# A subtracting product on TensorE and its copy on ScalarE change their places in the slot

## The chip, the cores and the metric

One Trainium2 chip, one core. The metric is the device time of one execution in microseconds. A profiled execution also gives a span, from its first to its last instruction.

## The reference

Input `x` is 64 graphs of 256 nodes with 256 features. A graph-attention layer adds its result to `x`; then a network of 30 steps runs over all 16,384 rows, and its result is added too. Cut to the steps, in which nearly all the time lies:

```python
def step(h, _):
    h = h + 0.01 * jnp.tanh(h)
    h = h * jax.nn.sigmoid(h)
    h = _layernorm(h, ln_w, ln_b)          # over the 256 features
    h = jnp.einsum('bsc,dc->bsd', h, W) + b  # 256 x 256
    return (h, None)
x, _ = jax.lax.scan(step, x, None, length=30)
```

## The kernel before

The first part of the program (some 660 us) is the graph layer; the change doesn't touch it. In the second part the rows are cut into units of 512 rows (four tiles of 128 rows by 256 features). Eight units make a batch, and there are four batches. A batch goes through its 30 steps with its state in SBUF; the units take turns, so unit number m of the stream is step m // 8 of one of the eight units. There are 960 of these turns (`SLOTS`). No planner orders the work: each engine has its own program, a loop over slots written by hand, and semaphores tie the programs together.

One turn of a unit is this chain of stages. ScalarE takes tanh (L630), GpSimd adds it to the state (L357), ScalarE takes Silu (L612). TensorE transposes the state with eight products of 128 columns against the identity (L501, "the transposes") into a pair of PSUM banks. ScalarE rounds all four tiles of this to the shorter `float32r` type, `g_hi` (L607, "the high copy"). The rest, `g_lo` = state − `g_hi`, is made in two ways: for tiles 0 to 2 VectorE subtracts (L792, `rest`), for tile 3 TensorE adds −1 times `g_hi` onto the transposed state in PSUM (L515, "the subtracting product") and ScalarE copies the difference out (L619, "the low copy"). Then TensorE multiplies: 24 products of 256 columns for a unit, `g_hi`·`w_hi`, `g_hi`·`w_lo` and `g_lo`·`w_hi` for each of four tiles and two blocks of features (L482, "the products", in `multiply`). VectorE takes the statistics of the layernorm from the state (L802), GpSimd makes the reciprocal root (L339, L343), and VectorE scales the products' sum, adds the constant and writes the next state (L812, or L825 in a batch's last step).

A slot of an engine holds these stages for different units, by the lags in `live(...)`. In slot j TensorE transposes unit j−2, multiplies unit j−4 and subtracts for unit j−2. ScalarE's slot j has the high copy of unit j−4, Silu of unit j−3, the low copy of unit j−4 and tanh of unit j. VectorE goes unit by unit: next state of u, `rest` of u+2, statistics of u+3. Semaphores that matter here: `f_tp` (transposes done), `f_hi` (high copy done, awaited by the subtracting product), `f_sub` (subtracting product done, awaited by the low copy), `f_lc` (low copy done, awaited by `rest`, by the products of the unit and, two units on, by the transposes), `f_lo` (`rest` done, awaited by the products and by the transposes two units on), `f_g` (Silu done, awaited by the transposes), `f_mm` (products done, awaited by L812).

At the start of every batch ScalarE also brings in the eight new units (`normalise`, L593, four instructions for a unit) ahead of tanh; these slots are called the boundary here.

Of the kernel before, what the change touches and what calls it, by code (L numbers as in the profile page):

```python
# [9 lines left out]
ACT = mybir.ActivationFunctionType  # L10
AX = mybir.AxisListType

P = 128
B, N, C = 64, 256, 256
HEADS, DH = 4, 64
NB = N // P
CB = C // P
# [14 lines left out]
UT = 4  # L32
# [9 lines left out]
DT = 3  # L42


def freed(eng, sem, count):

    if not (isinstance(count, int) and count <= 0):
        eng.wait_ge(sem, count)
# [19 lines left out]
def build(nc, x, adj, gnn_w, gnn_a, ln_w, ln_b, ffn_w, ffn_b, x1, out):  # L68
    ctx = ExitStack()
    with ctx:  # L70
        def sb(name, shape, dt=F32):
            return ctx.enter_context(nc.sbuf_tensor(name, shape, dt))

        def sem(name):
            return ctx.enter_context(nc.semaphore(name))
# [70 lines left out]
        GR = 4  # L146
# [3 lines left out]
        g_lo = sb("g_lo", [P, GR, UT, CB, P], F32R)  # L150
# [3 lines left out]
        ps = ctx.enter_context(nc.psum_tensor("ps", [P, 8, 512], F32))  # L154
# [59 lines left out]
        f_sub = sem("g_hi_subtracted")  # L214
        f_lc = sem("g_lo_copied")
        f_mm = sem("product_done")
# [162 lines left out]
        def _(pe):  # L379
# [17 lines left out]
            def slot(k, j, live):  # L397
# [58 lines left out]
                if live(-5) and j % 2 == 1:  # L456
# [9 lines left out]
                    last.then_inc(s_wh, 1)  # L466

            scan_slots(pe, HALVES, HBODY, (-6, -5, -3, -1, 2, 3), slot, peeled=2)

            def multiply(m0, m, tiles, blocks=range(CB)):  # L470

                q, r = 4 + (m % 2) * 2, m % GR
                if tiles[0] == 0:
                    pe.wait_ge(f_lo, m0 + m + 1)
                    pe.wait_ge(f_lc, m0 + m + 1)

                    if not (isinstance(m0, int) and m0 + m < 2):
                        pe.wait_ge(f_z, m0 + m - 1)
                parts = [(g, w, c) for c in blocks for g, w in ((g_hi, w_hi), (g_hi, w_lo), (g_lo, w_hi))]
                for t in tiles:  # L480
                    for n, (g, w, c) in enumerate(parts):
                        last = nc.tensor.matmul(ps[:, q + t // 2, t % 2 * C:(t % 2 + 1) * C],  # L482
                                                g[:, r, t, c], w[:, c], start=(c == 0 and n == 0),
                                                stop=(c == CB - 1 and n == len(parts) - 1),
                                                skip_group_check=len(blocks) < CB)
                return last

            def slot(k, j, live):
                m0 = k * UNITS
                if live(2):  # L490

                    m = j - 2
                    q = (m % 2) * 2
                    pe.wait_ge(f_g, m0 + m + 1)
                    freed(pe, f_lo, m0 + m - 1)
                    freed(pe, f_lc, m0 + m - 1)

                    for t in range(UT):
                        for c in range(CB):
                            col = (t % 2 * CB + c) * P  # L500
                            last = nc.tensor.matmul(ps[:, q + t // 2, col:col + P],  # L501
                                                    state[:, m % UNITS, t * C + c * P:t * C + (c + 1) * P],
                                                    ident[:], start=(t % 2 + c == 0), stop=True,
                                                    is_transpose=True, skip_group_check=True)
                    last.then_inc(f_tp, 1)
                if live(4):
                    multiply(m0, j - 4, range(UT // 2))
                    multiply(m0, j - 4, [UT // 2], blocks=[0])
                if live(2):

                    m = j - 2
                    q, r = (m % 2) * 2, m % GR
                    pe.wait_ge(f_hi, m0 + m + 1)
                    for t in range(DT, UT):
                        last = nc.tensor.matmul(ps[:, q + t // 2, t % 2 * C:(t % 2 + 1) * C], neg_ident[:],  # L515
                                                g_hi[:, r, t].rearrange("p c n -> p (c n)"), start=False,
                                                stop=True, skip_group_check=True)
                    last.then_inc(f_sub, 1)
                if live(4):
                    multiply(m0, j - 4, [UT // 2], blocks=range(1, CB))  # L520
                    multiply(m0, j - 4, range(UT // 2 + 1, UT)).then_inc(f_mm, 1)

            scan_slots(pe, SLOTS, UNITS, (2, 4), slot)


        @block.scalar
        def _(act):
            def slot(k, j, live):
# [44 lines left out]
                if live(5) and j % 2 == 1:  # L573
# [5 lines left out]
                    nc.scalar.activation(neg[:, r], att[:, g % GBODY], ACT.Exp).then_inc(s_ex, 1)  # L579

            scan_slots(act, HALVES, HBODY, (-6, -4, -3, 0, 2, 5), slot, peeled=2)

            def normalise(b, u):

                act.wait_ge(f_ld[b % 2][u], 16 * (b // 2 + 1))
                if b == 0:
                    act.wait_ge(f_sh, 1)
                else:
                    act.wait_ge(f_tp, (b * STEPS - 1) * UNITS + u + 1)
                    act.wait_ge(f_bn, (b * STEPS - 1) * UNITS + u + 1)  # L590
                for t in range(UT):
                    tile = (b * UNITS + u) * UT + t
                    last = nc.scalar.activation(state[:, u, t * C:(t + 1) * C],  # L593
                                                x1_sb[:, b % 2, u, t * C:(t + 1) * C], ACT.Identity,
                                                bias=x_shift[:, tile:tile + 1], scale=x_rstd[:, tile:tile + 1])
                last.then_inc(f_n, 1)
                act.wait_ge(f_n, b * UNITS + u + 1)

            def slot(k, j, live, batch=None):
                m0 = k * UNITS  # L600
                if live(4):

                    m = j - 4
                    q, r = (m % 2) * 2, m % GR
                    act.wait_ge(f_tp, m0 + m + 1)
                    freed(act, f_mm, m0 + m - GR + 1)
                    nc.scalar.activation(g_hi[:, r], ps[:, q:q + 2].rearrange("p b (t c n) -> p (b t) c n", t=2, c=CB),  # L607
                                         ACT.Copy).then_inc(f_hi, 1)
                if live(3):
                    m = j - 3  # L610
                    act.wait_ge(f_u, m0 + m + 1)
                    nc.scalar.activation(state[:, m % UNITS], state[:, m % UNITS], ACT.Silu,  # L612
                                         scale=1.0 / GAIN).then_inc(f_g, 1)
                if live(4):

                    m = j - 4
                    q, r = (m % 2) * 2, m % GR
                    act.wait_ge(f_sub, m0 + m + 1)
                    nc.scalar.activation(g_lo[:, r, DT:UT],  # L619
                                         ps[:, q + 1, DT % 2 * C:2 * C].rearrange("p (t c n) -> p t c n", c=CB,  # L620
                                                                                  n=P),
                                         ACT.Copy).then_inc(f_lc, 1)
                if live(0):
                    m = j
                    if batch is None:
                        act.wait_ge(f_z, m0 + m + 1 - UNITS)
                    else:
                        normalise(batch, m)
                    freed(act, f_u, m0 + m - TR + 1)
                    nc.scalar.activation(th[:, m % TR], state[:, m % UNITS], ACT.Tanh,  # L630
                                         scale=1.0 / GAIN).then_inc(f_t, 1)

            for b in range(BATCHES):
                first = b * STEPS
                for j in range(UNITS):
                    slot(first, j, lambda l, s=first * UNITS + j: s >= l, batch=b)
                with act.Fori(first + 1, first + STEPS) as k:
                    for j in range(UNITS):
                        slot(k, j, lambda l: True)
            for j in range(4):  # L640
                slot(BATCHES * STEPS, j, lambda l, j=j: l > j)


# [233 lines left out]
```

## Time and profile before

| | us |
|---|---|
| median of three runs (lowest, highest) | 4361.22 (4360.77, 4362.36) |
| the profiled execution's own time | 4361.73 |
| its span | 4359.9 |
| TensorE busy in the span | 4270.2 |
| VectorE busy | 4235.2 |
| ScalarE busy | 3730.0 |
| GpSimd busy | 3399.6 |

The engines work side by side, so the busy times don't add up. What matters is which of them never waits, slot by slot.

### The profile page before, as it was taken

The numbers are of one execution on the slowest core, as the hardware profiler recorded it, in microseconds if no ns is written. First come the engines' busy times: TensorE is split into PE (matmuls) and PEld (weight loads), VectorE is DVE, ScalarE is ACT, GpSimd is POOL, SyncE is SP. The second block draws the span as 40 slices with busy tenths as digits, with TensorE's granted clock in tenths as the row PEclk, the third lists the DMA queues.
The fourth block names the chain that finished last, engine by engine and source line by source line (L and its number), as shares of the span: only waits on it lengthen the run. The fifth ranks groups of instructions, "written<-read, shape, count | busy, mean of one in ns | idle before, by whom it ended". The sixth has DMA issues, their size and how long they took to land.

```text
span 4359.9 us, 105701 instructions
## 1 busy us (share of the span) xinstructions
PE 4270.2 (98%) x36300; PEld 4196.3 (96%) x36300; DVE 4235.2 (97%) x8731; ACT 3730.0 (86%) x5698; POOL 3399.6 (78%) x2464
## 2 busy tenths in 40 slices
PE   7999997999999999999999999999999999999999
PEld 6889887999999999999999999999999999999999
DVE  7999997999999989999999999999999899999999
ACT  6999998888888898888888888888888988888887
POOL 1222217998888889988888889988888899888887
PEclk9999998999999999999999999999999999999999
DMA  2222222000000020000000010000000100000001
GB/s 63 82 82 84 80 75 87 0 0 0 0 0 0 0 77 0 0 0 0 0 0 0 14 63 0 0 0 0 0 0 0 39 0 0 0 0 0 0 0 39
DMA packets 87707, 85.54 MB, mean 20 GB/s; under 512 B 4721, under 2 KB 87537, under 8 KB 87665
## 3 DMA queue, kind: packets, MB, share of 16 engines
q1 hardware_dynamic: 87664, 85.08, 6.2%
q8 instruction: 14, 0.23, 0.0%
q14 instruction: 29, 0.23, 0.0%
HBM read 51.51 MB, written 33.55 MB: 20 GB/s over the span
## 4 chain that ended last, share of the span: by engine, by line
PE 95%; ACT 3%; issue 1%; DVE 1%; DMA 0%; SPq 0%; POOL 0%; ACTq 0%; DVEq 0%; POOLq 0%
PE ps L482 60%; PE ps L501 19%; PE ps L429 5%; PE ps L464 3%; PE ps L515 2%; PE ps L406 2%; PE ps L417 2%; ACT state L593 1%; ACT g_hi L607 1%; PE ps L441 1%; PE ps L453 1%; ACT state L612 0%; ACT g_lo L619 0%; DVE x_sb L706 0%; ACT th L630 0%
## 5 line engine op out<-in xcount | busy, mean ns | idle before, releaser
L357 POOL TENSOR_TENSOR state<-state,th 128x1024 f32<-128x1024 f32 x960 | 2291.8, 2410 | 58.6 <-ACT th L630 58.6
L482 PE MATMUL ps<-w_hi,g_hi 128*128 128x256 f32 x7680 | 2228.6, 290 | 0.0
L482 PE MATMUL ps<-w_lo,g_hi 128*128 128x256 f32 x7680 | 2145.5, 279 | 0.0
L482 PE MATMUL ps<-w_hi,g_lo 128*128 128x256 f32 x7680 | 2143.4, 279 | 0.0
L812 DVE SCALAR_TENSOR_TENSOR state<-ps,rstd,c_bc 128x256 f32<-128x256 f32 x3712 | 1539.5, 477 | 36.0 <-PE ps L482 19.3
L482 PEld LDWEIGHTS ps<-w_hi,g_lo 128*128 128x128 f32 x7680 | 1452.9, 189 | 0.0
L607 ACT ACTIVATE g_hi<-ps 128x1024 fp32r<-128x1024 f32 x960 | 987.7, 1029 | 541.9 <-PE ps L501 541.9
L482 PEld LDWEIGHTS ps<-w_hi,g_hi 128*128 128x128 f32 x7680 | 1448.6, 189 | 0.0
L482 PEld LDWEIGHTS ps<-w_lo,g_hi 128*128 128x128 f32 x7680 | 1446.8, 188 | 0.0
L802 DVE BATCH_NORM_STATS2 st<-state 128x6 f32<-128x512 f32 x1920 | 1271.2, 704 | 15.2 <-ACT state L612 15.2
L501 PE MATMUL ps<-ident,state 128*128 128x128 f32 x7680 | 997.3, 273 | 24.1 <-ACT state L612 24.1
L630 ACT ACTIVATE th<-state 128x1024 f32<-128x1024 f32 x960 | 1018.5, 1061 | 1.0
L612 ACT ACTIVATE state<-state 128x1024 f32<-128x1024 f32 x960 | 1007.1, 1049 | 0.0
L792 DVE TENSOR_TENSOR g_lo<-ps,g_hi 128x768 fp32r<-128x768 f32 x960 | 909.7, 948 | 6.9 <-ACT g_lo L619 6.9
L501 PEld LDWEIGHTS ps<-ident,state 128*128 128x128 f32 x7680 | 862.4, 141 | 24.9 <-ACT state L612 24.9
L343 POOL TENSOR_TENSOR rstd<-ve,exponent 128x8 f32<-128x8 f32 x480 | 791.5, 1649 | 68.8 <-POOL ve L339 0.2
L619 ACT ACTIVATE g_lo<-ps 128x256 fp32r<-128x256 f32 x960 | 362.1, 377 | 0.8 <-PE ps L515 0.8
L339 POOL TENSOR_TENSOR ve<-st,eps_sum 128x8 f32<-128x8 f32 x480 | 99.9, 208 | 298.7 <-DVE st L802 288.2
L515 PE MATMUL ps<-g_hi,neg_ident 128*128 128x256 f32 x960 | 271.7, 283 | 33.1 <-ACT g_hi L607 33.1
L429 PE MATMUL ps<-state 128*128 128x64 f32 x2048 | 255.7, 278 | 1.9 <-DVE state L718 1.9
L429 PEld LDWEIGHTS ps<-state 128*128 128x128 f32 x2048 | 238.3, 191 | 18.7 <-ACT state L534 1.5
L543 ACT ACTIVATE x_sb<-x_sb,nmx 128x256 f32<-128x256 f32 x512 | 253.3, 508 | 2.4 <-DVE x_sb L730 2.4
(80 smaller groups left out, 2537.0 us busy)
## 6 DMA issues: line engine op xcount, KB each, us to landing
xin<-in_x SPq DMA_DIRECT2D x64, 256.0 KB, 2.7
xres<-in_x SPq DMA_DIRECT2D x64, 256.0 KB, 2.7
x_scratch<-xres SPq DMA_DIRECT2D x64, 256.0 KB, 2.2
x_sb<-x_scratch SPq DMA_DIRECT2D x32, 512.0 KB, 8.7
out<-x_sb SPq DMA_DIRECT2D x32, 512.0 KB, 3.0
gw<-in_L_gnn_W SPq DMA_DIRECT2D x1, 256.0 KB, 2.7
a_bc<-in_L_gnn_a SPq DMA_DIRECT2D x1, 256.0 KB, 4.3
adj_i<-in_adj SPq DMA_DIRECT2D x1, 256.0 KB, 4.5
```

Source lines behind the costliest of these rows:

```text
L343: nc.gpsimd.tensor_tensor(rstd[:, pair], ve[:, pair], exponent[:].rearrange("p (u t) -> p u t", t=UT), ALU.pow).then_inc(f_rs, 2)
L357: nc.gpsimd.tensor_tensor(state[:, j], state[:, j], th[:, j % TR], ALU.add).then_inc(f_u, 1)
L429: last = nc.tensor.matmul(ps_o[:, i * C + h * DH:i * C + (h + 1) * DH], ets[:, r, h, jb], wh[:, g4, jb, h * DH:(h + 1) * DH], start=(jb == ...
L482: last = nc.tensor.matmul(ps[:, q + t // 2, t % 2 * C:(t % 2 + 1) * C], g[:, r, t, c], w[:, c], start=(c == 0 and n == 0), stop=(c == CB - ...
L501: last = nc.tensor.matmul(ps[:, q + t // 2, col:col + P], state[:, m % UNITS, t * C + c * P:t * C + (c + 1) * P], ident[:], start=(t % 2 + ...
L607: nc.scalar.activation(g_hi[:, r], ps[:, q:q + 2].rearrange("p b (t c n) -> p (b t) c n", t=2, c=CB), ACT.Copy).then_inc(f_hi, 1)
L612: nc.scalar.activation(state[:, m % UNITS], state[:, m % UNITS], ACT.Silu, scale=1.0 / GAIN).then_inc(f_g, 1)
L619: nc.scalar.activation(g_lo[:, r, DT:UT], ps[:, q + 1, DT % 2 * C:2 * C].rearrange("p (t c n) -> p t c n", c=CB, n=P), ACT.Copy).then_inc( ...
L630: nc.scalar.activation(th[:, m % TR], state[:, m % UNITS], ACT.Tanh, scale=1.0 / GAIN).then_inc(f_t, 1)
L792: V.tensor_tensor(g_lo[:, r, 0:DT].rearrange("p t c n -> p (t c n)"), ps[:, q:q + 2].rearrange("p b n -> p (b n)")[:, 0:DT * C], g_hi[:, r ...
L802: last = V.bn_stats(st[:, u, t:t + 2].rearrange("p a b -> p (a b)"), state[:, u, t * C:(t + 2) * C].rearrange("p (t c) -> p c t", t=2))
L812: last = V.scalar_tensor_tensor(state[:, u, t * C:(t + 1) * C], ps[:, q + t // 2, t % 2 * C:(t % 2 + 1) * C], rstd[:, u, t:t + 1], c_bc[:] ...
```

## The change

The subtracting product of unit j−2 leaves its place in the middle of the slot's products and stands behind all of them. The products of a unit are then issued in one call. ScalarE's low copy of that unit goes from its place between Silu and tanh to the beginning of the next slot, ahead of the next high copy; the lag in its condition is 5 in place of 4, and the slots at the end are 5 in place of 4. No instruction is added or removed.

```diff
                 if live(4):
-                    multiply(m0, j - 4, range(UT // 2))
-                    multiply(m0, j - 4, [UT // 2], blocks=[0])
+                    multiply(m0, j - 4, range(UT)).then_inc(f_mm, 1)
                 if live(2):
                     m = j - 2
...
                     last.then_inc(f_sub, 1)
-                if live(4):
-                    multiply(m0, j - 4, [UT // 2], blocks=range(1, CB))
-                    multiply(m0, j - 4, range(UT // 2 + 1, UT)).then_inc(f_mm, 1)
```

```diff
             def slot(k, j, live, batch=None):
                 m0 = k * UNITS
+                if live(5):
+                    m = j - 5
+                    q, r = (m % 2) * 2, m % GR
+                    act.wait_ge(f_sub, m0 + m + 1)
+                    nc.scalar.activation(g_lo[:, r, DT:UT],
+                                         ps[:, q + 1, DT % 2 * C:2 * C].rearrange("p (t c n) -> p t c n", c=CB,
+                                                                                  n=P),
+                                         ACT.Copy).then_inc(f_lc, 1)
                 if live(4):
                     m = j - 4
...
                     nc.scalar.activation(state[:, m % UNITS], state[:, m % UNITS], ACT.Silu,
                                          scale=1.0 / GAIN).then_inc(f_g, 1)
-                if live(4):
-                    m = j - 4
-                    q, r = (m % 2) * 2, m % GR
-                    act.wait_ge(f_sub, m0 + m + 1)
-                    nc.scalar.activation(g_lo[:, r, DT:UT],
-                                         ps[:, q + 1, DT % 2 * C:2 * C].rearrange("p (t c n) -> p t c n", c=CB,
-                                                                                  n=P),
-                                         ACT.Copy).then_inc(f_lc, 1)
                 if live(0):
...
-            for j in range(4):
+            for j in range(5):
                 slot(BATCHES * STEPS, j, lambda l, j=j: l > j)
```

## Rows read from the trace of the kernel before

**Rows 1.** The page: busy time of each engine (us, share, instructions), and the last chain.

```profile
PE 4270.2 (98%) x36300; PEld 4196.3 (96%) x36300; DVE 4235.2 (97%) x8731; ACT 3730.0 (86%) x5698; POOL 3399.6 (78%) x2464
...
PE 95%; ACT 3%; issue 1%; DVE 1%; DMA 0%; SPq 0%; POOL 0%; ACTq 0%; DVEq 0%; POOLq 0%
```

**Rows 2.** Waits of 1700 to 2300 us: total us, times, longest.

```profile
ACT g_hi L607 <- PE ps L501: 91.9, 158, 0.7
POOL ve L339 <- DVE st L802: 48.9, 64, 0.8
```

**Rows 3.** Timeline of one slot, all engines: start us, us, what.

```profile
2450.70 1.04 PE L501 MATMUL ps<-ident,state 128*128 128x128 f32 x8
...
2451.49 0.36 PE L482 MATMUL ps<-w_hi,g_hi 128*128 128x256 f32 x1
...
2451.77 1.03 ACT L607 ACTIVATE g_hi<-ps 128x1024 fp32r<-128x1024 f32 x1 [0.50 <-PE ps L501]
...
2453.34 0.28 PE L515 MATMUL ps<-g_hi,neg_ident 128*128 128x256 f32 x1
...
2453.46 0.29 PE L482 MATMUL ps<-w_hi,g_hi 128*128 128x256 f32 x1
...
2453.66 0.39 ACT L619 ACTIVATE g_lo<-ps 128x256 fp32r<-128x256 f32 x1
...
2453.94 1.06 ACT L630 ACTIVATE th<-state 128x1024 f32<-128x1024 f32 x1
...
2454.38 0.28 PE L482 MATMUL ps<-w_hi,g_lo 128*128 128x256 f32 x1
...
2454.49 1.04 PE L501 MATMUL ps<-ident,state 128*128 128x128 f32 x8
...
2454.69 1.66 DVE L812 SCALAR_TENSOR_TENSOR state<-ps,rstd,c_bc 128x256 f32<-128x256 f32 x4
...
2455.57 1.03 ACT L607 ACTIVATE g_hi<-ps 128x1024 fp32r<-128x1024 f32 x1 [0.57 <-PE ps L501]
...
2456.27 0.95 DVE L792 TENSOR_TENSOR g_lo<-ps,g_hi 128x768 fp32r<-128x768 f32 x1
```

**Rows 4.** Waits of the whole span.

```profile
PE ps L515 <- ACT g_hi L607: 33.1, 28, 2.3
```

**Rows 5.** Timeline of ScalarE over one boundary.

```profile
1578.32 1.03 ACT L607 ACTIVATE g_hi<-ps 128x1024 fp32r<-128x1024 f32 x1 [0.58 <-PE ps L501]
...
1619.85 1.00 ACT L607 ACTIVATE g_hi<-ps 128x1024 fp32r<-128x1024 f32 x1
1620.75 1.05 ACT L612 ACTIVATE state<-state 128x1024 f32<-128x1024 f32 x1
...
1623.31 1.03 ACT L607 ACTIVATE g_hi<-ps 128x1024 fp32r<-128x1024 f32 x1 [0.29 <-PE ps L501]
```

**Rows 6.** Timeline of TensorE at the end of that boundary.

```profile
1620.90 0.39 PE L515 MATMUL ps<-g_hi,neg_ident 128*128 128x256 f32 x1 [1.17 <-ACT g_hi L607]
...
1622.16 1.04 PE L501 MATMUL ps<-ident,state 128*128 128x128 f32 x8
```

**Rows 7.** Timeline at the end of the first batch's filling, ScalarE and TensorE.

```profile
701.87 1.05 ACT L612 ACTIVATE state<-state 128x1024 f32<-128x1024 f32 x1
...
703.31 1.04 PE L501 MATMUL ps<-ident,state 128*128 128x128 f32 x8
```

**Rows 8.** Busy time by stretch, with TensorE's granted clock (PEclk, share of 2.4 GHz).

```profile
677.00:692.00 15.00, 9.67 (x43) 8.29 (x44) 5.65 (x8) 14.90 (x24) 8.09 (x6) 0.53 0.75 239
...
1578.32:1623.31 44.99, 36.08 (x300) 34.50 (x299) 33.69 (x65) 44.44 (x68) 30.91 (x22) 1.00 0.52 172
...
1630.00:2480.00 850.00, 850.00 (x7416) 850.00 (x7415) 846.00 (x1574) 719.26 (x899) 763.25 (x481) 1.00 0.00 0
```

**Rows 9.** The page's costliest groups: busy us, mean ns of one, idle before.

```profile
L482 PE MATMUL ps<-w_hi,g_hi 128*128 128x256 f32 x7680 | 2228.6, 290 | 0.0
L482 PE MATMUL ps<-w_lo,g_hi 128*128 128x256 f32 x7680 | 2145.5, 279 | 0.0
```

## The prediction

> **What bounds the kernel now.** I read the page first, then the waits of a stretch inside a batch, then one slot in order of time, then a boundary. The page puts three engines near full, TensorE at 98% and VectorE at 97%, and the last chain runs over TensorE for 95% of the span [rows 1]. Busy shares alone don't say which of two full engines leads, so I looked at who waits for whom. Between 1700 and 2300 us only two rows remain: ScalarE's high copy waits for the transposes, 91.9 us in 158 slots, and GpSimd waits for statistics. No row of TensorE is among them [rows 2]. The reader is to see that inside a batch the subtracting product already finds its high copy done: the copy starts at 2451.77, lasts 1.03, ends at 2452.80, and the product starts at 2453.34, so 0.54 us are to spare [rows 3]. TensorE is never idle for 850 us on end, and its 7416 products there, at 33 for a slot (8 transposes, 24 products, 1 subtracting), are 224.7 slots of 3.78 us [rows 8]. That is the pace. VectorE follows closely, busy 846 of these 850 us [rows 8], and L812 starts at 2454.69, just behind the last product's end at 2454.38 + 0.28 = 2454.66 [rows 3].
>
> Where then does TensorE wait at this product? In the whole span 33.1 us, 28 times [rows 4]; with none of it inside a batch, it belongs to the boundaries and the first filling. In the boundary shown, ScalarE's high copy waits for TensorE at 1578.32 and next at 1623.31; in the nine slots between, ScalarE doesn't wait at all until 0.29 us at the very end [rows 5]. Nine slots at TensorE's pace are 34.0 us; these took 44.99. So ScalarE sets the pace there, at (1619.85 − 1578.32) / 8 = 5.19 us a slot, and TensorE's wait of 1.17 us for the high copy [rows 6] is where its spare time shows.
>
> **The change part by part.** No instruction comes or goes, so all that can change is order, waits and the cost of switching.
>
> *Inside a batch, the wait.* It is satisfied before the change, by 0.54 us, so moving it gains nothing: 0 us of the 928 slots at TensorE's pace (960 less four times eight).
>
> *Inside a batch, the new place of the low copy.* The subtracting product takes the last product's place, start 2454.38 and end 2454.66. The copy now starts 0.04 behind its product (2453.34 + 0.28 = 2453.62, copy at 2453.66), so at 2454.70, and with 0.39 it ends at 2455.09 [rows 3]. Behind it on ScalarE stands the next high copy, which waits for the transposes until 2455.57: 0.48 us to spare, because the copy fills the idle time of 0.57 that stood there [rows 3]. Tanh moves up into the copy's old place, from 2453.94 to about 2453.66, and ends as the copy becomes ready. On VectorE `rest` awaits the copy at 2456.27, or 0.11 sooner because `f_mm` now comes one product earlier: at least 1.07 us to spare. `rest` done at 2456.27 + 0.95 = 2457.22 is awaited by the transposes two slots on, at about 2458.27 (2454.49 and 3.78): 1.05 more. So this costs 0; it would cost only beyond 0.48 us on ScalarE or 1.07 on VectorE.
>
> *Inside a batch, the switching.* The subtracting product stands between two products now, and the next one takes 0.29 in place of 0.28 [rows 3]. A group row bounds this better. The `g_hi`·`w_hi` products mean 290 ns against 279 for those with `w_lo` [rows 9]; 8 to a slot, that is 88 ns extra per slot. The first one behind the transposes takes 0.36 against 0.279, which is 0.081 (up to 0.086 with rounding) [rows 3, 9]. So 0.002 to 0.007 is left for the product behind the subtracting one; rounding the other way, down to −0.003. I take 0.002, the lower row, since the larger share is the transposes': 928 × 0.002 = 1.9 us gained, between a loss of 2.8 and a gain of 6.5. In the new place it hands over to the transposes. No row shows that pair. The nearest is a product handing over to the transposes, 2454.38 to 2454.49, 0.11, no more than between products [rows 3], and the subtracting product, like the product that stands there now, is of `float32r` operands; so 0. The bounds are −0.003 and +0.01 a slot, the resolution of these times: 2.8 us gained to 9.3 lost. The far row is the opposite switch, the 0.08 behind the transposes; it is a rival below.
>
> *At the boundaries.* TensorE is no longer stopped in mid-slot. But right behind the high copy ScalarE does Silu, and the next transposes wait for that. Silu ends at 1620.75 + 1.05 = 1621.80 [rows 5]; the gap from a ScalarE end to the TensorE start it releases is 0.05 (high copy end 1620.85, subtracting product 1620.90 [rows 5, 6]), so the transposes can start at 1621.85. They start now at 1622.16 [rows 6], behind the nine products that were held up. So the wait doesn't go, it divides. The stage before released its transposes 5.19 us earlier, at 1616.66; with 3.78 − 0.12 of work the subtracting product could follow at 1620.32, waits until 1620.90, and then the transposes wait until 1621.85. ScalarE carries the same instructions in these slots and leads as before, so the rate of 5.19 stays. What can be had is the end of the boundary: transposes 0.31 earlier, and the high copy behind them at 1622.16 + 1.15 − 0.31, 1623.00, just as ScalarE becomes free (1623.31 − 0.29 = 1623.02). Gain 0.29 for each of three boundaries. At the end of the first filling Silu ends at 702.92, so 702.97 in place of 703.31 [rows 7], 0.34. Together 3 × 0.29 + 0.34 = 1.2 us. On VectorE `rest` will wait for the late low copy in these slots, some 5.19 − 3.78 = 1.4 us each, in place of its wait for the products; that is idle time it has.
>
> *The clock there.* TensorE is granted its full level, 2.4 GHz, through the boundary, though it waits in each slot (1.00, busy 36.08 of 44.99); in the first filling, after the long idle time, it is granted 0.53 on the mean, so mostly the 1.2 GHz level [rows 8]. The waits after the change are as long in sum and shorter singly, so I count 0. The Trainium skill, "TensorE: Matmul & The Clock Gate", Part 1, says that activity releases the clock and idleness throttles it again; by the trace's 1.00 this adds nothing here, and were it to bite it would be the third rival.
>
> Sum: 1.2 + 1.9 = 3.1 us less. The profiled execution's own time is 4361.73 (1.83 over its span), so 4358.6 on its scale. It lies 0.51 above the median of the runs, 4361.22; from that the forecast is 4358.1, and I say 4358.
>
> **The rivals.**
>
> *First, faster: the wait vanishes.* If all 33.1 us went [rows 4], the time would be 4328. Against it: ScalarE has no idle time in those slots to give back [rows 5]. It decides only if the transposes were not held by Silu.
>
> *Second, slower: the switch.* If the pair subtracting product and transposes costs what transposes and product cost, 0.08 a slot, that is 928 × 0.08 = 74 us, 4432. It counts as slower from 0.013 a slot on (8.7 + 3.1 us over 928 slots). For it: the array does show one dear switch in each slot. Against it: the switch in that direction, behind a product, shows 0.11 [rows 3].
>
> *Third, slower: the clock falls* in the boundaries, because the waits now stand on both sides of the subtracting product. At 1.2 GHz a slot's work is at most 2 × 3.78 = 7.56; nine slots then take up to 68 us in place of 45, 23 more, three times, 69 in all: up to 4427. The granted 1.00 speaks against it.
>
> *Fourth, slower: the low copy comes late* for the high copy or `rest`. Each 0.1 us beyond the margins of 0.48 and 1.07 costs every slot 0.1, so 93 us. Only if the copy's release took ten times the 0.04 shown.
>
> *The change does nothing that shows* is nearly my forecast.
>
> **How the numbers follow.** A measurement of this kernel can tell about 0.2%, 8.7 us, from no change, so within 4352.5 and 4369.9 is the same. The forecast with its bounds has 0.78: gains of 1.2 + 6.5 + 2.8 = 10.5 at one end (4350.7), and a loss of 2.8 + 9.3 − 1.2 = 10.9 at the other (4372.1). The first rival has 0.04, the second 0.06, the third 0.01, the fourth 0.03. The 0.08 that is left lies at and beyond the forecast's ends: 0.06 on the faster side, where its bound already passes 4352.5, and 0.02 on the slower. Faster: 0.04 + 0.06 = 0.10. Slower: 0.06 + 0.01 + 0.03 + 0.02 = 0.12. The same: 0.78. The range is 4351 to 4369, the ends of the forecast drawn in a little at the top, where a full unit of resolution in every slot is unlikely.
>
> **What would show it.** Slots of 3.78 us inside a batch, without a wait of TensorE; a low copy that starts some 0.9 us before the high copy in ScalarE's former idle time; that idle time, 0.57, gone before the low copy but for some 0.48 before the high one. At the boundaries waits of TensorE for Silu at L501 beside a smaller rest at L515, high copies still 5.19 us apart, and VectorE's wait at L792 for the low copy. I am wrong if the transposes start later behind the subtracting product than behind a product, if the rows of L515's wait disappear without new ones at L501, or if the granted clock falls.

## The result: 46 us faster, and the profile after

The changed kernel took 4314.89 us in the median (4313.13 to 4316.51), the kernel before beside it 4361.35 (4360.77 to 4362.36): a ratio of 0.9893, interval 0.9881 to 0.9905. The forecast was 4358, its range ended at 4351. The gain is 46.5 us where 3 were foretold.

The page after, first the engines' busy times, then the last chain:

```profile
PE 4231.1 (98%) x36300; PEld 4153.1 (96%) x36300; DVE 4206.0 (97%) x8731; ACT 3748.8 (87%) x5698; POOL 3396.3 (79%) x2464
...
PE 95%; ACT 3%; issue 1%; DVE 1%; DMA 0%; SPq 0%; ACTq 0%; POOL 0%; DVEq 0%; POOLq 0%
```

TensorE has the same instructions as in [rows 1] and 39 us less of busy time; the chain lies on it as before. Inside a batch the waits are still those of two other engines (1700 to 2300 us):

```profile
ACT g_hi L612 <- PE ps L501: 82.2, 161, 0.6
POOL ve L339 <- DVE st L798: 43.5, 60, 0.7
```

TensorE has no row, as in [rows 2]. So no wait was removed there, and yet the slots are shorter. Busy time by stretch, one boundary and then the inside of a batch:

```profile
1568.74:1613.43 44.69, 37.95 (x300) 34.97 (x299) 33.64 (x64) 44.40 (x68) 31.00 (x22) 1.00 0.53 174
1630.00:2440.00 810.00, 810.00 (x7162) 810.00 (x7161) 810.00 (x1520) 699.28 (x869) 736.02 (x466) 1.00 0.00 0
```

Inside, TensorE's 7162 instructions are 217.0 slots of 33 in 810 us, 3.732 us each; before it was 3.782 [rows 8]. That is 0.050 for each of 928 slots, 46.4 us: nearly the whole gain. The granted clock is 1.00 in both, so it isn't the clock. The boundary took 44.69 in place of 44.99.

Where in the slot the time went is seen in the chain of one stretch (start us, us, what). Before:

```profile
2000.66 0.87 PE ps L501 x8
2001.53 1.72 PE ps L482 x15
2003.25 0.11 PE ps L515
2003.36 1.06 PE ps L482 x9
2004.43 0.87 PE ps L501 x8
2005.30 1.77 PE ps L482 x15
2007.07 0.12 PE ps L515
2007.19 1.03 PE ps L482 x9
```

And after:

```profile
2000.80 0.87 PE ps L501 x8
2001.67 2.74 PE ps L482 x24
2004.41 0.12 PE ps L514
2004.53 0.87 PE ps L501 x8
2005.40 2.74 PE ps L482 x24
```

The transposes take 0.87 in both, the subtracting product 0.11 to 0.12 in both. The 24 products are what differs: 1.72 + 1.06 = 2.78 and 1.77 + 1.03 = 2.80 before, 2.74 after. Read the before column down: one slot has its first 15 products short and its last 9 long (1.06 / 9 = 118 ns), the next has the first 15 long (1.77 / 15 = 118) and the last 9 short. In the records of the trace the products follow each other at one of two pitches (the time from one start to the next), about 113.4 ns ("fast") and about 117.8 ns ("slow"). Each time the subtracting product passes, the pitch changes from one to the other; the transposes hand it on to the next slot. The durations show the same two levels; the rows of one line are its instructions with least, median and greatest ns, 1630 to 2430 us. Before:

```profile
L482 PE MATMUL ps<-w_lo,g_hi x1691: 276/281/283, 1630.7 to 2429.7; 128*128 128x256 f32 x188
```

After:

```profile
L482 PE MATMUL ps<-w_lo,g_hi x1715: 276/276/283, 1630.0 to 2429.6; 128*128 128x256 f32 x191
```

What changed is the share of slow products: the median product is a slow one before and a fast one after.

### The profile page after: what moved, and what is told of

Its sections match the earlier page's. It is cut to its first block, busy times and chain, and to the rows that moved or that the text cites. A ratio compares the mean times of both kernels' runs of the same rounds, so it can differ in the third digit from the quotient of the medians.

```text
span 4314.7 us, 105817 instructions
## 1 busy us (share of the span) xinstructions
PE 4231.1 (98%) x36300; PEld 4153.1 (96%) x36300; DVE 4206.0 (97%) x8731; ACT 3748.8 (87%) x5698; POOL 3396.3 (79%) x2464
## 4 chain that ended last, share of the span: by engine, by line
PE 95%; ACT 3%; issue 1%; DVE 1%; DMA 0%; SPq 0%; ACTq 0%; POOL 0%; DVEq 0%; POOLq 0%
PE ps L482 59%; PE ps L501 19%; PE ps L429 6%; PE ps L464 3%; PE ps L514 3%; PE ps L406 3%; PE ps L417 2%; ACT state L589 1%; ACT state L617 1%; PE ps L441 1%; PE ps L453 1%; ACT g_hi L612 1%; ACT g_lo L602 0%; DVE x_sb L702 0%; DMA lnb<-in_L_ffn_ln_b 0%
## 5 line engine op out<-in xcount | busy, mean ns | idle before, releaser
L808 DVE SCALAR_TENSOR_TENSOR state<-ps,rstd,c_bc 128x256 f32<-128x256 f32 x3712 | 1539.8, 478 | 0.0
L501 PE MATMUL ps<-ident,state 128*128 128x128 f32 x7680 | 999.3, 273 | 39.8 <-ACT state L617 39.8
L626 ACT ACTIVATE th<-state 128x1024 f32<-128x1024 f32 x960 | 1007.2, 1049 | 1.0
L501 PEld LDWEIGHTS ps<-ident,state 128*128 128x128 f32 x7680 | 863.0, 141 | 45.6 <-ACT state L617 40.0
```

The costliest lines, as they stand in the source:

```text
L501: last = nc.tensor.matmul(ps[:, q + t // 2, col:col + P], state[:, m % UNITS, t * C + c * P:t * C + (c + 1) * P], ident[:], start=(t % 2 + ...
L808: last = V.scalar_tensor_tensor(state[:, u, t * C:(t + 1) * C], ps[:, q + t // 2, t % 2 * C:(t % 2 + 1) * C], rstd[:, u, t:t + 1], c_bc[:] ...
```

## The experiments

In these kernels `multiply(m0, m, a, b)` issues products a to b−1 of the 24 of a unit, in the order of before; so `0, 15` and `15, 24` around the subtracting product are the kernel before. Theory A, on which the first expectations rest, says that the subtracting product flips the pitch of the products behind it and that the transposes hand the level on. Slots are worked out from a window of 1630 to 2430 us as above, or from the chain.

### The order on TensorE alone, and on ScalarE alone

e1 is the kernel before with TensorE's new order only:

```diff
-                    multiply(m0, j - 4, range(UT // 2))
-                    multiply(m0, j - 4, [UT // 2], blocks=[0])
+                    last = multiply(m0, j - 4, 0, 24)
+                    last.then_inc(f_mm, 1)
...
-                if live(4):
-                    multiply(m0, j - 4, [UT // 2], blocks=range(1, CB))
-                    multiply(m0, j - 4, range(UT // 2 + 1, UT)).then_inc(f_mm, 1)
```

e2 is the changed kernel with TensorE's old order, so that ScalarE's alone is new:

```diff
-                    multiply(m0, j - 4, range(UT)).then_inc(f_mm, 1)
+                    last = multiply(m0, j - 4, 0, 15)
...
+                if live(4):
+                    multiply(m0, j - 4, 15, 24).then_inc(f_mm, 1)
```

> The change's first half alone: the subtracting product behind all products of the slot, the low copy in its old place between Silu and tanh. Theory A (two levels of the product stream): in the trace before, products follow each other after 113.5 or 117.8 ns, the level flips at the subtracting product and is kept over transposes that follow a product; with the subtracting product in front of the transposes every slot runs at 113.5. Then TensorE's order alone brings it: 4313 to 4319 us, slots of 3.73 us. Theory B (the low copy's place on ScalarE is what helps): near the kernel before, 4355 to 4363 us. ScalarE will wait for the low copy until the slot's end, which delays its high copy by some 0.4 us; the high copy has 1.5 us to spare now.

> The change's second half alone: the low copy at the beginning of ScalarE's next slot, the subtracting product in its old place after 15 of 24 products. Theory A: the stream still flips in every slot, 4358 to 4363 us, slots of 3.77 and 3.79 us in turn. Theory B: 4313 to 4325 us.

Measured: e1 4317.75, ratio 0.9899 (0.9883 to 0.9916); e2 4361.09, ratio 1.0001 (0.9991 to 1.001). TensorE's order alone brings all but some 3 us, ScalarE's alone nothing. In e1 ScalarE waits at its low copy in every slot, as the timeline of ScalarE over one slot shows:

```profile
2451.29 0.38 ACT L617 ACTIVATE g_lo<-ps 128x256 fp32r<-128x256 f32 x1 [0.54 <-PE ps L516]
2451.57 1.05 ACT L628 ACTIVATE th<-state 128x1024 f32<-128x1024 f32 x1
2452.52 1.02 ACT L605 ACTIVATE g_hi<-ps 128x1024 fp32r<-128x1024 f32 x1
```

That wait of 0.54 replaces the one at the high copy and costs nothing, since ScalarE has as much to spare. The move of the low copy is no part of the gain.

### Other places for the subtracting product

The subtracting product stands behind 23 products (e3, shown), 21 (e5) or 12 (e6); ScalarE's order is the new one in e3 and e5, the old one in e6:

```diff
-                    multiply(m0, j - 4, range(UT)).then_inc(f_mm, 1)
+                    last = multiply(m0, j - 4, 0, 23)
...
+                if live(4):
+                    multiply(m0, j - 4, 23, 24).then_inc(f_mm, 1)
```

e4, from the kernel before, has two products of 128 columns in the old place:

```diff
-                        last = nc.tensor.matmul(ps[:, q + t // 2, t % 2 * C:(t % 2 + 1) * C], neg_ident[:],
-                                                g_hi[:, r, t].rearrange("p c n -> p (c n)"), start=False,
+                        for c in range(CB):
+                            col = (t % 2 * CB + c) * P
+                            last = nc.tensor.matmul(ps[:, q + t // 2, col:col + P], neg_ident[:],
+                                                    g_hi[:, r, t, c], start=False,
...
```

e9, from the changed kernel, has the old place in one slot of eight:

```diff
+                cut = 15 if j % UNITS == 3 else 24
...
-                    multiply(m0, j - 4, range(UT)).then_inc(f_mm, 1)
+                    last = multiply(m0, j - 4, 0, cut)
...
+                if live(4) and cut < 24:
+                    multiply(m0, j - 4, cut, 24).then_inc(f_mm, 1)
```

> Both halves of the change, but the subtracting product stands before the slot's last product, after 23 of 24. Theory A: the level flips there and the transposes behind that one product keep it, so whole slots alternate between 113.5 and 117.8 ns; the full gain is lost: 4355 to 4363 us. If instead the gain grows with the distance that the subtracting product is moved (9 products bring 46 us, so 8 bring 41): about 4320 us.

> The kernel before, with the subtracting product split into two of 128 columns, in the old place after 15 products. Theory A with a flip at each of them: they cancel, the level is the same before and behind them and in all slots. One instruction more for each slot, some 0.11 us, or 102 us over 928 slots: at the fast level 4315 + 102, some 4417 us (4510 if all slots keep the slow one). Without a cancelling (the pair flips as one does): 4361 + 102, some 4463 us.

> Both halves of the change, but three products stand behind the subtracting product (it comes after 21 of 24). In the trace before the stream needs about three products to go from one level to the other behind it (115, 118, 120, 117 ns). Theory A, mended after the run with one product left: the subtracting product pushes the stream from the fast level to the slow one, transposes that come before it has settled bring it back to fast, transposes behind a settled slow stream keep it slow. With three left it is about settled, so slots alternate and the time is 4355 to 4363 us; if it isn't, 4313 to 4318 us and all slots of 3.73. A gain that grows evenly with the distance moved would give 6/9 of 46, about 4330 us.

> The kernel before with the subtracting product three products earlier, after 12 of 24, low copy in its old place. Theory A: the level still flips once in each slot, and over two slots as many products run slow as before (one slot's 12 and the next one's 12): 4358 to 4364 us. A gain that grows with the distance in the other direction as well would make it 15 us slower, 4376.

> The changed kernel, but in one slot of eight the subtracting product stands after 15 of 24 products again. Theory A (the level of the product stream keeps itself up until something disturbs it): from that slot on the stream stays at 117.8 ns for all slots until the next such slot flips it back, so half of all products are slow: 4352 to 4363 us, stretches of eight slots of 3.83 and 3.73 us. Theory L (the cost is local to the slot in which the subtracting product stands between products): 4315 + 46/8, 4319 to 4323 us.

Measured: e3 4314.4, ratio 0.9891 (0.9875 to 0.9908); e4 4464.22, 1.0237 (1.022 to 1.0254); e5 4375.34, 1.0031 (1.0019 to 1.0042); e6 4376.13, 1.0035 (1.0023 to 1.0048); e9 4328.61, 0.9925 (0.9908 to 0.9941).

e3 is against theory A in its simple form. With one product behind the subtracting one the slots are all fast, though a flip carried over the transposes should have made every second one slow. e5, with three products left behind, repeats slow, slow, fast. Its chain:

```profile
2000.85 2.48 PE ps L484 x21
...
2004.68 2.48 PE ps L484 x21
...
2008.50 2.40 PE ps L484 x21
```

The extra is 0.08 us for 21 products in two slots of three, 0.053 a slot, about the 0.050 of before; the three products behind it take 0.35 to 0.36 in every slot, where three at the shorter pitch would take 0.34, and that makes the 14 us by which it is slower than before. None of its three expectations was met. So the place matters, but not by a simple rule that these runs could give.

e6 measures something else. Its slots are irregular, 3.74 to 3.88, but its products are nearly all fast (median 276 ns from 1630 to 2430 us), although the subtracting product with its old operands stands among them. What it loses lies mostly at the subtracting product: in half of the slots the next product starts 0.12 us behind it, in the other half 0.20. One slot of the second kind (PEld is the load of the stationary operand into TensorE):

```profile
2017.12 1.03 ACT L606 ACTIVATE g_hi<-ps 128x1024 fp32r<-128x1024 f32 x1 [0.64 <-PE ps L502]
2018.20 0.19 PEld L515 LDWEIGHTS ps<-g_hi,neg_ident 128*128 128x128 f32 x1
2018.22 0.37 PE L515 MATMUL ps<-g_hi,neg_ident 128*128 128x256 f32 x1
```

The high copy ends at 2018.15 and the load starts 0.05 behind it. So it does in all of the 211 slots recorded there but one (0.07); in the kernel before the load starts some 0.3 us or more behind the copy's end. Three products earlier, the subtracting product meets the high copy's end, and its weight load waits in every slot, though no row of the waits shows it. That its time agrees with the 4376 of a gain that grows with the distance is chance: by the same rule e5 should have come to 4330.

e4 shows that two halves don't cancel each other: the halves take 0.17 in place of 0.12, the nine products behind them 1.10 to 1.11 in place of 1.03 to 1.06, 0.11 a slot together, or 102 us in 928 slots, which is the 103 measured. Its slots still alternate, with 1.77 and 1.72 for the first 15 products.

e9 puts one subtracting product in its old place among seven at the end, and so shows what one costs (chain; the slot with the split, and the one behind it):

```profile
2017.97 0.87 PE ps L502 x8
2018.85 1.72 PE ps L484 x15
2020.57 0.11 PE ps L518
2020.68 1.06 PE ps L484 x9
2021.74 0.87 PE ps L502 x8
2022.62 2.83 PE ps L484 x24
2025.45 0.12 PE ps L518
2025.57 0.87 PE ps L502 x8
2026.44 2.74 PE ps L484 x24
```

The slot takes 3.77 (2017.97 to 2021.74), the next one 3.83, all its 24 products slow (2.83), and then the stream is fast again. By the finer times of the trace, 3.772 + 3.821 − 2 × 3.733 = 0.127 in each group of eight slots, 14.7 us in 116 groups; 4328.61 − 4314.89 is 13.7. This is the flip and its carrying over, seen alone: the transposes do hand the level on to the next slot. Behind that slot the stream is fast again, and what brings it back isn't shown. So both expectations missed: theory A let the stream stay slow until the next such slot (4352 to 4363), and a cost in that slot alone would have been 4319 to 4323.

### What in the subtracting product does it

e7, e10 and e11 are the kernel before with other operands of the subtracting product, which stays in its place and writes where it did. They leave out the subtraction for tile 3, so their results are not the layer's. e7:

```diff
-                        last = nc.tensor.matmul(ps[:, q + t // 2, t % 2 * C:(t % 2 + 1) * C], neg_ident[:],
-                                                g_hi[:, r, t].rearrange("p c n -> p (c n)"), start=False,
+                        last = nc.tensor.matmul(ps[:, q + t // 2, t % 2 * C:(t % 2 + 1) * C], g_hi[:, r, t, 0],
+                                                w_hi[:, 0], start=False,
...
```

e10, and below it e11:

```diff
-                                                g_hi[:, r, t].rearrange("p c n -> p (c n)"), start=False,
+                                                w_hi[:, 0], start=False,
...
```

```diff
-                        last = nc.tensor.matmul(ps[:, q + t // 2, t % 2 * C:(t % 2 + 1) * C], neg_ident[:],
+                        last = nc.tensor.matmul(ps[:, q + t // 2, t % 2 * C:(t % 2 + 1) * C], w_lo[:, 0, 0:P],
...
```

e8 is the changed kernel, where VectorE's next state also waits for the subtracting product:

```diff
+                dve.wait_ge(f_sub, m0 + m + 3)
...
```

> The kernel before with an ordinary product (stationary g_hi, moving w_hi) in the place of the subtracting one, so tile 3's rest is not subtracted and the result is changed. If it is the 25th instruction in the run of products that flips the level (whichever operands it has): 4358 to 4364 us, slots of 3.77 and 3.79 in turn. If it is the exchange of operands (stationary minus identity, moving g_hi): no flip, all slots alike, 4313 to 4318 us at the fast level, 4405 at the slow one.

> The kernel before, in the old place after 15 products, with minus identity stationary as in the subtracting product but w_hi moving as in the products (so tile 3's rest is not subtracted and the result is changed). With an ordinary product there all slots were fast, 4308.6 us. If the stationary operand is what disturbs the stream: 4358 to 4364 us, flips. If it is the moving operand: 4306 to 4312 us, no flips.

> The counterpart: in the old place, g_hi moving as in the subtracting product, a block of w_lo stationary (result changed likewise). If the moving operand disturbs the stream: 4358 to 4364 us, flips. If the stationary one, minus identity, does: 4306 to 4312 us.

> The changed kernel, but VectorE's next state waits for the subtracting product too, so it is released one product later, as before the change. Theory C (the gain comes from VectorE being released earlier, since it is busy 99.5% of the time before): 4355 to 4363 us. Theory A: TensorE keeps 3.73 us a slot, 4314 to 4320 us, a little more if VectorE then sets the pace.

Measured: e7 4308.6, ratio 0.9878 (0.9862 to 0.9895); e10 4345.56, 0.9963 (0.9949 to 0.9977); e11 4361.72, 1.0 (0.9991 to 1.001); e8 4315.33, 0.9894 (0.9877 to 0.991).

The first operand in the code stays in the array (stationary), the second moves through it. In e7 both operands are those of an ordinary product, and a 25th product in the old place disturbs nothing: all 24 are fast. With `g_hi` moving against a block of `w_lo` (e11) the alternation is exactly that of before. With the minus-identity stationary and `w_hi` moving (e10) there is a third pattern: in every slot the first 15 fast (1.72), the last 9 slow (1.06). Both expectations for e10 missed. So it is neither a 25th instruction nor the place in PSUM that it writes; it is what this product reads. The minus-identity isn't needed for the alternation (e11), but with `g_hi` not moving it makes slow products too (e10), so neither operand alone decides. Since the values differ as well in these three, they can't tell values from addresses; the runs of the next part can.

e8 tests whether VectorE, released earlier or later by TensorE, sets the pitch. Three executions took 4314.43 to 4315.99, so no. The fourth, the profiled one, took 4335.0, and shows something else. Its busy time by stretch, in the first batch and in the third:

```profile
900.00:1500.00 600.00, 600.00 (x5177) 600.00 (x5176) 590.42 (x1100) 515.03 (x628) 521.98 (x320) 1.00 0.00 0
2600.00:3300.00 700.00, 700.00 (x6190) 700.00 (x6190) 700.00 (x1313) 604.63 (x751) 634.64 (x400) 1.00 0.00 0
```

The first batch ran at 600 × 33 / 5177 = 3.825 a slot, the others at 3.732, in one execution of one program with the same clock. All its products were slow until the next boundary. So with the subtracting product at the end either level can keep itself up, though in e9 slow products lasted for one slot only; 232 slots at 0.093 are 21.6 us for such a batch.

### The same program with buffers elsewhere in SBUF

e12, from the kernel before, drops an unused buffer, so that all buffers behind it, `state`, `th`, `g_hi` and `g_lo` among them, lie 704 bytes lower:

```diff
-        spare = sb("spare", [P, 176])
```

e13, from the kernel before, moves the minus-identity alone; e14 is the same with 16 in place of 112; e15 makes e13's edit on the changed kernel, and e16 is the changed kernel again:

```diff
-        neg_ident = sb("neg_ident", [P, P], F32R)
+        neg_old = sb("neg_old", [P, P], F32R)
...
+        neg_pad = sb("neg_pad", [P, 112])
+        neg_ident = sb("neg_ident", [P, P], F32R)
```

> The kernel before without the unused 704 bytes per partition that lie between the weights and the state buffers, so state, tanh, g_hi and g_lo lie 704 bytes lower. Theory D (the two levels are a meeting of the weight load's and the product's reads at certain addresses): another level or share of slow products, a change of over 10 us either way. Theory A without addresses: 4358 to 4364 us, the same flips.

> The order of the kernel before, with the subtracting product in the middle of the slot; only the minus-identity lies elsewhere in SBUF, 210,304 bytes per partition higher, so that it stands to g_hi (modulo 1024 bytes) as the weights stand to g_hi and g_lo in the products: 64 bytes, in place of 704. Theory D (what disturbs the stream of products is how the subtracting product's two operands lie to each other): the slots come to 3.73 us without any change of order, 4306 to 4318. Rival E (a product whose operands are g_hi as the weights and a small matrix as the moving side disturbs wherever they lie): slots of 3.772 and 3.795 as before, 4358 to 4364.

> The control for the one above: the order before, the minus-identity moved nearly as far (384 bytes less), so that its distance to g_hi modulo 1024 bytes is 704 as before. Theory D: 4358 to 4364, no change. If the place of the matrix itself decides and not its distance, this run goes the way of the one above: 4306 to 4318 for both.

> The changed kernel with the minus-identity moved to the distance of 64 bytes: the version that may beat both. Theory D: the subtracting product behind all products disturbs nothing now (4315), so what is left is at most the one flip at the end of the slot: 4306 to 4316. Rival E: 4313 to 4317, as the changed kernel.

> The changed kernel itself on the same chip as the three above, to compare with them: 4313 to 4317 by every theory; up to 4336 in an execution whose first batch stays at the slow level, as one was seen to do.

Measured: e12 4410.59, ratio 1.0112 (1.0095 to 1.0129); e13 4333.0, 0.9935 (0.9922 to 0.9948); e14 4361.11, 1.0 (0.9991 to 1.0008); e15 4399.88, 1.0079 (1.0063 to 1.0094); e16 4314.18, 0.9891 (0.9877 to 0.9905).

No instruction and no value differs in e12 to e14 from the kernel before, only addresses. e12 is 49 us slower, and its products are mostly slow, and of more than two lengths:

```profile
L481 PE MATMUL ps<-w_lo,g_hi x1666: 274/281/287, 1630.2 to 2429.9; 128*128 128x256 f32 x186
```

e13 is 28 us faster than before with the order of before. Its chain:

```profile
2002.08 0.87 PE ps L503 x8
2002.95 1.72 PE ps L484 x15
2004.67 0.12 PE ps L517
2004.79 1.04 PE ps L484 x9
2005.83 0.87 PE ps L503 x8
2006.71 1.72 PE ps L484 x15
```

No slot has 1.77 any more: the flip is gone, and the slots are all 3.75 (2002.08 to 2005.83). The subtracting product still costs 0.02 more there than at the end of the slot, so the expected 4306 to 4318 was missed by 15. Rival E, no effect of the place, is refuted; e14, moved almost as far but with the distance to `g_hi` modulo 1024 bytes unchanged, alternates as before and is no faster, so it isn't the moving as such.

e15 fell on the far side of both theories: 4400. Its rows, instructions of a line from 1630 to 2430 us:

```profile
L484 PE MATMUL ps<-w_lo,g_hi x1670: 281/281/281, 1629.8 to 2429.9; 128*128 128x256 f32 x186
```

And its busy time in the last batch:

```profile
3500.00:4200.00 700.00, 700.00 (x6039) 700.00 (x6038) 688.89 (x1282) 600.80 (x733) 623.74 (x398) 1.00 0.00 0
```

Every product is slow, 700 × 33 / 6039 = 3.825 a slot, in all four batches: the level of e8's first batch. Four batches at 21.6 us on top of 4314 are 4400, what was measured. One of its six executions took 4377.48, 22 less than the others, as much as one batch at the fast level; it was not profiled. The changed kernel's own addresses gave the fast level in 11 of the 12 batches profiled (its own, e8, e16). So the level that a batch settles at goes with an address here, and a place that is good in the middle of the slot is bad at its end. Beside e13 this says more: the very order that gains 46 us with the minus-identity in its first place costs 67 us with it in the second (4399.88 against 4333.0). The gain belongs to the order and these addresses together.

No kernel that computes the whole is faster than the changed one (4314.89, and 4314.18 in e16); e3 is its equal.

## Why the prediction was wrong, step by step

*What bounds the kernel:* right. TensorE sets the pace and doesn't wait inside a batch. But the pace of 3.78 was taken as what its work costs, where it was a mean over slots of two lengths, and in each some products at a slower pitch.

*The wait inside a batch, 0:* right; there was none to remove.

*The low copy's new place, 0:* right. One slot after, all engines:

```profile
2452.13 0.28 PE L482 MATMUL ps<-w_hi,g_lo 128*128 128x256 f32 x1
2452.25 0.28 PE L514 MATMUL ps<-g_hi,neg_ident 128*128 128x256 f32 x1
2452.37 1.04 PE L501 MATMUL ps<-ident,state 128*128 128x128 f32 x8
2452.45 1.66 DVE L808 SCALAR_TENSOR_TENSOR state<-ps,rstd,c_bc 128x256 f32<-128x256 f32 x4
2452.61 0.36 ACT L602 ACTIVATE g_lo<-ps 128x256 fp32r<-128x256 f32 x1
...
2453.52 1.03 ACT L612 ACTIVATE g_hi<-ps 128x1024 fp32r<-128x1024 f32 x1 [0.55 <-PE ps L501]
```

The copy starts 0.08 behind its product's end (0.04 were taken) and 0.55 are left before the high copy; 0.48 were foretold. L808 still starts 0.04 behind the last product's end, so VectorE, now busy all of the 810 us, still follows TensorE.

*The switching, a gain of 1.9 us, between a loss of 12.1 and a gain of 9.3:* this step failed. It asked what the one product next to the subtracting one costs, and read it from that product's duration (0.29 against 0.28 [rows 3]) and from the means of the groups (290 against 279 [rows 9]). The difference of the groups is indeed the transposes' doing: after the change it is still 288 against 277. But all three groups fell by 2 ns, and it isn't the neighbour that pays, it is every product up to the next subtracting one. Measured, the term is 0.050 a slot, 46.4 us; the forecast's far end was 0.007 + 0.003. The bound was made of rows that stand next to the moved instruction, and the effect lies in all the others. That the result fell below the range is therefore no stretch of the priced term but another effect, which the sum didn't hold. The hint was in the kernel before: 15 products in 1.72 us in one slot and in 1.77 in the next, in the chain above. That the same 15 instructions, without a wait, have two lengths needs a cause, and none was asked for. Of the signs named beforehand, slots that stay at 3.78 us failed to show, and none of the three signs of being wrong looked at the products' pitch. The new place itself was rightly priced: subtracting product to transposes is 0.12, a product to the subtracting one 0.12.

*The boundaries, 0.29 each:* right, 44.99 − 44.69 = 0.30. The wait divides as foretold (TensorE at one slot of a boundary):

```profile
1606.10 0.38 PE L514 MATMUL ps<-g_hi,neg_ident 128*128 128x256 f32 x1 [0.32 <-ACT g_hi L612]
1607.05 1.09 PE L501 MATMUL ps<-ident,state 128*128 128x128 f32 x8 [0.56 <-ACT state L617]
```

0.32 and 0.56, where 1.17 stood at one place [rows 6]. In the whole span, with the longest wait at L501 from the first filling:

```profile
PE ps L501 <- ACT state L617: 39.8, 29, 23.4
PE ps L514 <- ACT g_hi L612: 10.4, 24, 2.3
```

So the first rival, that all 33.1 us of [rows 4] go, is refuted: its 4328 lies nearer to the result than the forecast does, but by a mechanism that isn't there. ScalarE leads in the boundary as before, with its high copies 5.18 us apart.

*The clock, 0:* right; 1.00 in both stretches. *The second rival,* a dear switch to the transposes, isn't there (0.12). *The fourth,* a late low copy, isn't either.

What is shown: the gain is the share of slow products; the subtracting product in its old place brings slow products in; it does so by what it reads and where that lies, since other operands (e7) or another address with the same values (e13, beside e14) in the same place take the alternation away. What stays open: which relation of addresses gives which pattern, and why. Only `neg_ident` was moved in e13 and e14, so its own place and its distance to `g_hi` aren't told apart; a sweep over addresses wasn't tried. Why the next product in e6 is late in only half of the slots, and the return to the fast level in e3 and e9, aren't explained either.

## What to carry to other kernels

Where an engine that sets the pace never waits, still compare the same run of instructions from slot to slot in the chain: here two lengths for the same work, without a wait, were the sign that a moved instruction could change the pitch of all of them, not of its neighbours alone. Bound such an edit by that spread (here 0.05 us on 15 products), not by the rows beside it. Before a gain of one per cent on a full TensorE is put down to an order, run both orders once with an operand at another address: here that alone gave between −0.7% and +1.1% with the old order, and with the minus-identity moved the new order was the slower one.

## What the runs showed of the hardware

Products of 256 columns, two `float32r` operands, each with its own weights, run at about 113.4 or about 117.8 ns from start to start, at a granted clock of 1.00 throughout; 928 slots at one level or the other are 3.732 or 3.825 us, 86 us in this kernel. The level holds over the transposes and over hundreds of slots, and after a boundary it can be another (e8), but in e9 slow products ended after one slot. It depends on where the operands lie in SBUF (e12, e13, e15) with the same instructions. The Trainium skill, "TensorE: Matmul & The Clock Gate", "Step-by-step: what each phase is for", says that TensorE reads the moving operand and the weights through two independent ports, so that loading the next weights takes no bandwidth from the running product. These runs don't show whether a read is delayed, or which. They show that the pitch changed by 4 ns with the address of one operand alone, and 4399.88 against 4314.18 (e15, e16) is what that cost here; why is open.
